# A four-layer graph network on one core: the last layer in steps of two node blocks, and the max pass with a zero-padded edge-weight product and 32 gathered slots

## The edit

Three edits.

1. **Last layer.** One step covers two source blocks: 25 steps for each pair instead of 49 (the last has one block). ACT issues the same 49 sigmoids, now written to every second fp32 place of `gate`; DVE issues one multiplication over 512 elements for two blocks, reading two neighbouring fp16 numbers of `c_blk` at each place; PE takes its weights from every second fp32 place. `gate` is a ring of four double steps (all of `scaled`), `weight` one of three (in `dlT`, `dlLT` and `idxT`). The places of preparation, split and fold are halved.
2. **Padding.** `c9` and `w9` are used with all 128 rows; rows 9 to 127 are zero. DVE clears `c9` at the start and `w9` before the max pass, and SP's loads of the max pass wait for that (`rest_zeroed`).
3. **Ring.** The max pass has 32 gathered places, 16 in `ring` and 16 in plane 4, and eight semaphores; POOL waits for the quad eight before instead of four. PE's loop has one round for 32 slots.

```
-AT_PREP, AT_ATT, AT_SPLIT, AT_FOLD, AT_AGG = 28, 36, (2, 6), (16, 20), (20, 24)
+TWOS = -(-BLOCKS // 2)
+IN_TWO = [min(2, BLOCKS - 2 * h) for h in range(TWOS)]
+AT_PREP, AT_ATT, AT_SPLIT, AT_FOLD, AT_AGG = 14, 18, (1, 3), (8, 10), (10, 12)
...
-        c9 = sb("c9", [9, D], bf16)
+        c9 = sb("c9", [P, D], bf16)
...
+        gate = scaled[:, :, :].rearrange("p b (i n k) -> p b i n k", i=2, k=2)
+        weight = [t.rearrange("p (i n k) -> p i n k", i=2, k=2) for t in (dlT[:, 0:4 * P], dlLT[:, 0:4 * P], idxT[:, 0:4 * P].bitcast(fp32))]
...
+        max_rows = [ring[:, s, 0:D] for s in range(RING)] + [far[:, s, :] for s in range((DEEP - 1) * RING)]
...
             sp.wait_ge(tab_written, 16 * CHUNKS * (L2 + 1))
+            sp.wait_ge(rest_zeroed, 1)
...
-            gather(L2, tab2, D)
+            pool.wait_ge(tab_written, 16 * CHUNKS * (L2 + 1))
+            for t in range(QUADS):
+                q = t % (DEEP * QPL)
+                pool.wait_ge(mm_done, used(L2, t * GROUP + GROUP - 1 - DEEP * RING))
+                for g in range(GROUP):
+                    at = t * GROUP + g
+                    pool.indirect_dma_start(max_rows[q * GROUP + g], None, tab2[:, :],
+                                            bass.IndirectOffsetOnAxis(idxT[:, at:at + 1], 0)).then_inc(max_rows_in[q], 16)
...
+            dve.memset(c9[:, :], 0.0)
...
+            dve.wait_ge(tab_written, 16 * CHUNKS * (L2 + 1))
+            dve.memset(w9[:, :, :], 0.0).then_inc(rest_zeroed, 1)
...
-                        if t >= 4:
-                            dve.wait_ge(pair_done, t - 3)
-                        dve.tensor_tensor(weight[:, t % 4], gate[:, t % 4], c_blk[:, 2 * q % ABUF:2 * q % ABUF + 2, :, k], ALU.mult).then_inc(weighted, 1)
+                        if t >= 3:
+                            dve.wait_ge(pair_done, t - 2)
+                        n = IN_TWO[k]
+                        dve.tensor_tensor(weight[t % 3][:, :, :, 0:n], gate[:, t % 4, :, :, 0:n], c_blk[:, 2 * q % ABUF:2 * q % ABUF + 2, :, 2 * k:2 * k + n],
+                                          ALU.mult).then_inc(weighted, 1)
...
-                        act.activation(gate[:, t % 4].rearrange("p k n -> p (k n)"), ps_adv(q), ACT.Sigmoid, bias=att[:, k, 0:1]).then_inc(gate_ready, 1)
+                        for j in range(IN_TWO[k]):
+                            last = act.activation(gate[:, t % 4, :, :, j], ps_adv(q).rearrange("p (i n) -> p i n", i=2), ACT.Sigmoid,
+                                                  bias=att[:, 2 * k + j, 0:1])
+                        last.then_inc(gate_ready, 1)
...
-                        last = pe.matmul(to, c9[:, :], w9[0:9, q, cut], start=False, stop=True)
+                        last = pe.matmul(to, c9[:, :], w9[:, q, cut], start=False, stop=True)
...
-                        for i, u in enumerate((2 * q, 2 * q + 1)):
-                            last = pe.matmul(ps_rows(u), weight[:, t % 4, i, 0:VB_COLS[u]], rows_view(3)[:, k, :], start=(k == 0), stop=(k == BLOCKS - 1))
+                        for j in range(IN_TWO[k]):
+                            for i, u in enumerate((2 * q, 2 * q + 1)):
+                                last = pe.matmul(ps_rows(u), weight[t % 3][:, i, 0:VB_COLS[u], j], rows_view(3)[:, 2 * k + j, :],
+                                                 start=(k == 0 and j == 0), stop=(2 * k + j == BLOCKS - 1))
```

More of the change, by code:

```diff
@@ L40 @@
 QPL = RING // GROUP
+DEEP = 2
 CREDIT = RING + GROUP
@@ L242, in gnn @@
         gathered = [sem(f"gathered{q}") for q in range(QPL)]
+        max_rows_in = [sem(f"max_rows_in{q}") for q in range(DEEP * QPL)]
         sel_ready = sem("sel_ready")
@@ L263, in gnn @@
         c_moved = sem("c_moved")
+        rest_zeroed = sem("rest_zeroed")
         zeroed = sem("zeroed")
@@ L386, in gnn @@
         w9 = part(4, 0, 1 + QPL, QPL // 2).bitcast(bf16).rearrange("p (q n) -> p q n", q=QPL)
-        sig = scaled
+        far = pl[:, 4, (1 + QPL + QPL // 2) * 512:(1 + QPL + QPL // 2) * 512 + (DEEP - 1) * RING * D].rearrange("p (r w) -> p r w", w=D)
+        max_rows = [ring[:, s, 0:D] for s in range(RING)] + [far[:, s, :] for s in range((DEEP - 1) * RING)]
         def used(p, s):
@@ L416, in stages_of @@
                 return q < lag
-            return q >= lag if isinstance(it, int) else True
+            return q >= lag if isinstance(it, int) and it == 0 else True
         @block.sync
@@ L1083, in split @@
                 w = VB_COLS[u]
-                dve.wait_ge(pair_done, BLOCKS * (u // 2 + 1))
+                dve.wait_ge(pair_done, TWOS * (u // 2 + 1))
                 if u >= 4:
@@ L1098, in _ @@
             for q in range(PAIRS + 1):
-                for k in range(BLOCKS if q < PAIRS else AT_SPLIT[1] + 1):
+                for k in range(TWOS if q < PAIRS else AT_SPLIT[1] + 1):
                     if q < PAIRS:
-                        t = q * BLOCKS + k
+                        t = q * TWOS + k
                         if k == 0:
@@ L1338, in _ @@
             for q in range(PAIRS + 1):
-                for k in range(BLOCKS if q < PAIRS else AT_AGG[1] + 1):
+                for k in range(TWOS if q < PAIRS else AT_AGG[1] + 1):
                     if q < PAIRS:
-                        t = q * BLOCKS + k
+                        t = q * TWOS + k
                         if k == 0:
@@ L1631, in max_step @@
                         cut = slice(g * P, (g + 1) * P)
-                        pe.matmul(to, ring[:, s, 0:D], ident, start=True, stop=False)
+                        pe.matmul(to, max_rows[h * RING + s], ident, start=True, stop=False)
                         for k in range(PARTS):
                             pe.matmul(to, hb_parts[k][:, bass.ds(first[g], P)], selT[:, q % 2, cut], start=False, stop=False)
-                        last = pe.matmul(to, c9[:, :], w9[0:9, q, cut], start=False, stop=True)
+                        last = pe.matmul(to, c9[:, :], w9[:, q, cut], start=False, stop=True)
                     last.then_inc(mm_done, GROUP)
@@ L1657, in max_step @@
                     last.then_inc(runT_done, 1)
-            for q in range(QPL):
-                max_step(0, q)
-            with pe.Fori(1, LOOPS) as i:
+            for h in range(DEEP):
                 for q in range(QPL):
-                    max_step(i, q)
+                    max_step(h, q, 0, h)
+            with pe.Fori(1, LOOPS // DEEP) as i:
+                for h in range(DEEP):
+                    for q in range(QPL):
+                        max_step(i * DEEP + h, q, i, h)
             for q in range(3):
@@ L1706, in _ @@
             for q in range(PAIRS + 1):
-                for k in range(BLOCKS if q < PAIRS else AT_FOLD[1] + 1):
+                for k in range(TWOS if q < PAIRS else AT_FOLD[1] + 1):
                     if q < PAIRS:
-                        t = q * BLOCKS + k
+                        t = q * TWOS + k
                         if k == 0 and q >= 2:
```

11 lines of the change are left out of this document (4 added, 7 removed).

## What the kernel has to compute

```
# third layer (L2), the "max pass"
msg_in = concat([h[src], h[dst], w[:, None]], axis=1)
msg = relu(msg_in @ W1 + b1) @ W2 + b2
agg = segment_max(msg, dst)            # 0 where a node has no edge
out = relu(concat([h, agg]) @ U1 + c1) @ U2 + c2
# fourth layer (L3), the "last layer"
att = sigmoid(x[src] @ W_att[:d] + x[dst] @ W_att[d:] + b_att)
messages = (x[src] @ W_msg + b_msg) * att
aggregated = segment_sum(messages, dst)
... GRU update with aggregated and x, then a norm over the nodes
```

## Where the time went without the edit

| | |
|---|---|
| median of 3 runs (lowest, highest) | 6111.06 us (6102.99, 6115.57) |
| the profiled execution's own time | 6071.99 us |
| its span (first to last instruction) | 6069.9 us |
| mean granted TensorE clock | 0.943 of full speed |
| busy share of the span | PE 87%, PE weight loads 63%, DVE 65%, ACT 46%, POOL 29% |
| chain that ended last | PE 66%, DVE 13%, issue 9%, ACT 4% |

### Profiler output for the unedited kernel

One profiled execution on the slowest core, in us unless ns is written; L12 is line 12 of the kernel. 1 busy time (PEld: TensorE's weight loads), 2 busy tenths in 40 slices (PEclk: granted clock), 3 DMA queues, 4 the chain that ended last, 5 costly groups with the idle time before them and its releaser, 6 DMA issues.

```text
span 6069.9 us, 111610 instructions
## 1 busy us (share of the span) xinstructions
PE 5266.9 (87%) x30743; PEld 3838.3 (63%) x30744; DVE 3972.0 (65%) x10172; ACT 2815.2 (46%) x7038; POOL 1738.2 (29%) x1720
## 2 busy tenths in 40 slices
PE   3788888999999997888888887999988998888888
PEld 2444447888888884444444445666666667777775
DVE  4999994443433335666666776555555556999996
ACT  3577772111111116777767775222222225666664
POOL 1000000000000003666666655666666660000001
PEclk8899999999999997898988887999999999999999
DMA  3355555555555532111111112333333331222220
GB/s 92 123 162 160 161 160 201 186 184 179 189 183 205 191 142 66 46 46 46 46 45 46 47 38 76 88 88 87 88 88 88 88 87 70 87 109 88 100 90 22
DMA packets 396064, 650.40 MB, mean 107 GB/s; under 512 B 99831, under 2 KB 338386, under 8 KB 370639
## 3 DMA queue, kind: packets, MB, share of 16 engines
q1 hardware_dynamic: 330844, 526.22, 25.9%
q0 software_dynamic: 54832, 117.48, 7.5%
q10 hardware_dynamic: 10052, 2.53, 0.2%
HBM read 511.57 MB, written 134.42 MB: 106 GB/s over the span
## 4 chain that ended last, share of the span: by engine, by line
PE 66%; DVE 13%; issue 9%; ACT 4%; SPq 3%; DMA 2%; DVEq 1%; another core or an unknown queue 1%; POOL 1%; ACTq 0%; POOLq 0%
PE ps L1523 20%; PE ps L1579 12%; PE ps L1714 6%; PE ps L1633 5%; PE ps L1642 4%; DVE scaled L1109 4%; PE ps L1649 3%; DVE rg L836 3%; PE ps L1635 3%; SPq L478 3%; PE ps L1636 2%; PE ps L1578 2%; PE ps L1507 2%; PE ps L1421 2%; DMA A_d<-scaled 1%
## 5 line engine op out<-in xcount | busy, mean ns | idle before, releaser
L551 POOL DMA_INDIRECT rg<-tab_L,idxT x1664 | 1649.8, 991 | 3137.5 <-DMA tab_L<-planes 2257.6
L1523 PE MATMUL ps<-planes 128*128 128x384 bf16 (+1 forms) x7350 | 1225.7, 327 | 20.1 <-DVE planes L849 16.7
L1523 PEld LDWEIGHTS ps<-planes 128*128 128x128 f16 (+1 forms) x7350 | 1036.8, 142 | 173.1 <-issue 23.5
L1265 ACT ACTIVATE scaled<-onehot,rg 128x128 f32<-128x128 f32 x2912 | 892.8, 388 | 372.9 <-PE ps L1579 190.1
L1579 PE MATMUL ps<-scaled,rg 128*128 128x512 f32 x1664 | 1018.0, 704 | 0.0
L1714 PE MATMUL ps<-planes,scaled 128*128 128x128 f32 (+1 forms) x4900 | 757.5, 298 | 89.5 <-DVE scaled L1109 89.3
L1578 PEld LDWEIGHTS ps<-rg,onehot 128*128 128x128 f32 x1664 | 335.4, 212 | 731.9 <-issue 385.3
L1109 DVE TENSOR_TENSOR scaled<-scaled,planes 128x256 f32<-128x256 f32 x1225 | 777.0, 720 | 10.6 <-DMA planes<-A_d 7.4
L1714 PEld LDWEIGHTS ps<-planes,scaled 128*128 128x128 f32 (+1 forms) x4900 | 628.7, 190 | 209.8 <-DVE scaled L1109 104.5
L1347 ACT ACTIVATE scaled<-ps,att 128x256 f32<-128x256 f32 x1225 | 568.7, 474 | 257.2 <-DVE scaled L1109 213.8
L1208 ACT ACTIVATE scaled<-ps 128x392 f16 x1184 | 549.7, 500 | 266.9 <-DMA A_d<-scaled 117.6
(11 more groups left out here) (257 smaller groups left out, 6334.4 us busy)
## 6 DMA issues: line engine op xcount, KB each, us to landing
planes<-A_d SPq DMA_DIRECT2D x196, 1568.0 KB, 8.2
A_d<-scaled SPq DMA_DIRECT2D x1184, 98.0 KB, 1.7
planes<-rows_d SPq DMA_DIRECT2D x209, 256.0 KB
rg<-tab_L,idxT POOLq DMA_INDIRECT x1664
real_row<-real_d SPq DMA_DIRECT2D x200, 32.0 KB, 4.1
planes<-w_d SPq DMA_DIRECT2D x209, 9.0 KB
tab_L<-planes SPq DMA_DIRECT2D x7, 476.0 KB, 3.1
x_keep<-planes SPq DMA_DIRECT2D x7, 448.0 KB, 3.1
```

The lines of the kernel that those rows point to most:

```text
L551: pool.indirect_dma_start(ring[:, q * GROUP + g, 0:width], None, table[:, :], bass.IndirectOffsetOnAxis(idxT[:, at:at + 1], 0)).then_inc(g ...
L1265: last = act.activation(scaled[:, s % 4, m * P:(m + 1) * P], onehot[:, q % 2, g, :], ACT.Copy, scale=ring[:, s, D + m:D + m + 1])
L1523: last = pe.matmul(ps_agg(u), a_blk[n % ABUF][:, 0:w, k], q_rows[l % 2][:, k].rearrange("p t n -> p (t n)"), start=(k == 0), stop=(k == BL ...
```

## On the chip

Change in run time: -2.5%.

| | before | changed |
|---|---|---|
| median of the runs, us | 6111.6 (6103.0 to 6115.6, 4 runs) | 5958.7 (5952.2 to 5963.4, 4 runs) |
| profiled execution, us | 6072.0 | 5956.9 |
| last layer, us | 869 | 705 |
| end of the last gather to the table load of ACT ahead of the last layer, us | 96.9 | 110.1 |

The ratio is 0.9751, 95% interval [0.9734, 0.9768]: faster by 153 us. Forecast were 265 us, 5846; the size of the gain is off by 112 us. The time lies inside the range 5680 to 5995, but 49 us above the upper end of the forecast's own 5790 to 5910: it is only inside because the range was widened for rival 2 (5986), which did not occur. That much of the hit is luck.

What follows compares the result with a forecast made beforehand. DVE was taken to bound the last layer, POOL's gathers plus quiet time the max pass. Gains of 247 and 18 us made 265 off 6111: 5846 us, own range 5790 to 5910, wider range 5680 to 5995.

Steps and rivals of the forecast that it cites:

- rival 2: Max pass: longer gather streams starve PE, 6.7 us a quad, 120 us more, time 5986; chance 0.08.
- The last layer: Double steps take the last layer from 869 us to 622, PE becoming the bound: gain 247 us.
- DVE's term: Last layer: double step 0.685 us, 25 of them 17.1, plus 3.2 other work: 20.3 us a pair against 34.8.
- rival 3: Last layer: pairs of fp16 counts no cheaper, double step 1.27 us, layer gains 12 us, time 6081; chance 0.07.
- 0.110 each: Last layer: PE's 196 passes a pair at 0.110 us, 21.6 us, plus 1.6 other work: 23.2.
- I charge 1.5 us of PE stall per pair: Last layer: late splits, covered by only two finished double steps each, stall PE 1.5 us a pair.
- 4 us for the beginning and end: Last layer: 4 us added to 25 pairs at 24.7 us (618), giving 622.
- The padding: Max pass: PE's quad falls from 5.16 to about 4.0 us, worth nothing until POOL is done; clearing loses 5 us.
- The ring: Max pass: 32 places cost 8 us at the start, gain 11 at the end and 20 in between.
- The reading of the cycle: Max pass: release, four gathers (4.83 us), about 1 us of quiet, release; PE's work and ring places not in it.
- Rival 1: Max pass: the ring frees POOL, 5.2 us a quad, gain 176 us instead of 20, time 5690; chance 0.27.
- Rivals 3 and 4: Last layer: the fourth has PE's weight loads at 8-byte steps slower, 0.23 us a pass, time 6429; chance 0.04.

Runs made afterwards that it cites:

- l_far: Double steps, padding, ring of 16, contiguous halves, DVE taking all 256 elements of the first block, then the second's: 6040.2 us beside 6071.8, ratio 0.995.
- l_sched: Changed kernel with ring of 16 and other last-layer places: splits behind double steps 1 and 7, folds 8 and 12, copies 16 and 21; ratio 0.9678 to kernel before.
- g_short: `l_sched` plus a short POOL pause (clearing 512 unused columns) between second and third gather of each max-pass quad; ratio 0.9677 to the kernel before.
- m_double: Kernel before with the double steps of the last layer alone, max pass untouched: 5954.7 us beside 6121.3, ratio 0.9730.

## Review

### Why the prediction was right or wrong

**The last layer: mechanism right, size off (247 forecast, 165 measured).** DVE's term held: a double step with neighbouring counts is 0.72 us from start to start, and `l_far` shows that without neighbours it would have been 1.19 (rival 3 had 1.27). PE became the bound, as forecast. Three terms of PE's sum were too small.

- "0.110 each" came from passes with contiguous weights. At 8-byte steps a pass takes 0.118, so 196 take 23.1 us instead of 21.6, some 39 us over 25 pairs: 29 for the steps (0.118 against 0.112) and 10 for 0.112 against 0.110.
- "I charge 1.5 us of PE stall per pair": a pair takes 27.6 us, less 23.1 and 1.6 leaves 2.9, so 1.4 too little, 35 us. The two splits themselves take 1.8. The rest is at the preparation, for which the prediction had "nothing" because it "lies under three finished double steps": it costs 1.05 us a pair, for ACT stood behind the fold and DVE had lost its lead. The earlier trace rows didn't carry ACT's wait for the fold, 30.6 us then, because it cost nothing then. With the copies behind 16 and 21 and the second split behind 7, 30 us come back.
- "4 us for the beginning and end": the last pair alone takes 11.6 us more than the others, which the trace of before had too (39.8 against 34.4).

By the Trainium skill (SBUF — State Buffer, Door 1: The DMA port swizzle) loads at 8-byte steps have two hits in a 16-byte line and should cost nothing more. The runs show 0.118 against 0.112, small but there 4900 times. For DVE the direction of that rule held and the full rate did not: 0.81 us with two counts side by side, 1.28 with every count 98 bytes from the last, 1.10 with the output written to two halves in turn, and 0.685 for the contiguous row.

**The padding: right.** The gap around the product has gone (a quad without gathers takes 4.2 us instead of 5.16, forecast was 4.0), and it is worth nothing: 0.9997. The two gaps that the prediction names add up to 0.2 us a slot and not to its 0.3; a slot took 0.74 us and takes 0.50, so 0.24.

**The ring: sign wrong.** Forecast was a gain (-11 and -20 against 8), measured a loss of 21 us alone and about 15 beside the padding. The step that failed is "at the end POOL is done eight quads ahead, and these run at PE's and DVE's pace ... gain 11". POOL's 832 gathers set the length of the pass at about 1.5 us each, and the ring changes none of them; what is left behind the last gather is pure addition, and it went from four quads to eight (18 us in the tails of both comparisons). The 8 us charged for the start did not come: on one chip the pass from its first gather to the table load takes 1406.3 us with the long ring and 1389.3 with the old one, and those 17 us are all in the tail. The 20 us for two quads that share one quiet time never came: in the changed kernel the first two streams have 32 and 12 gathers, and all 196 after them exactly four. The reading of the cycle (release, four gathers, quiet, release) was right in its effect and wrong in its ground: the quiet time is not 1 us by itself, it is what four gathers are short of 6.1.

**Rivals.** Rival 1 (the ring frees POOL) and rival 2 (longer streams starve PE) didn't occur: POOL gets one quad of places for each release, whatever the ring's size. Rivals 3 and 4 fell: 0.81 us for a double step, 0.118 for a pass. What rival 1 says of the mix pass has a slip: PE is busy 1155.8 us there, 5.6 for each of 208 quads and not below 5. It changes nothing, since 6.7 is more than that too.

**The 39 us** between the profiled execution of the kernel before (6072) and its median are one chip against another: the kernel before took 6072 and 6065 us on two more chips and 6121 and 6125 on two others. They lie in the two passes with gathers (streams of eight 11.79 or 11.96 us, of four 6.09 or 6.20); the last layer doesn't show them (`l_sched` and `g_short`, one of each kind, both have 26.1 us a pair). The traces of before and after alone would therefore put a loss of 21 us on the mix pass (1384 and 1405 us from its first gather to the max pass's), which the change doesn't touch; `m_double` has 1410 there.

### What to carry to other kernels

When an engine stops being the bound, reprice the waits that cost nothing until then, above all copies in the queue of an engine that runs ahead: their places were chosen for the old pace. A deeper ring between a producer that sets the pace and its consumers gives no pace; here it only made the tail behind the last transfer longer. A pass price is good only for the step of its weights; and when two outcomes of a layout are possible, cost both engines that touch it. Look at the last round of a loop by itself if its shape differs.

### What the runs showed of the hardware that was not expected

- Gathers by POOL (128 rows each) take 1.5 us each in a stream (6.1 us for four, 48.1 for 32), with 1.25 us between their starts in streams of four. When POOL goes at that rate, PE's semaphore changes are seen late, in the median 4.0 us at the relu of the kernel before; when it goes at 1.68 us a gather or slower, after 0.04 us.
- Written to two halves 1 KB apart in turn, a DVE product of 512 elements takes 1.10 us instead of 0.81; with counts 98 bytes apart 1.28.
- Weights at 8-byte steps: 0.118 us a pass instead of 0.112.
- fp32 passes that alternate between 128 and 56 columns of weights: 0.198 us a pass instead of 0.118.
